# All ten one-hot fields of the first step by products, and GpSimd's gathers of tile n + 2 behind the Gram products of tile n

### Which function is being tuned?

```python
e = jnp.stack([tbl_0[ids[:, 0]], ..., tbl_25[ids[:, 25]]], axis=1)       # 2048 x 26 x 128
combined = jnp.concatenate([e, r_dense_x[:, None, :]], axis=1)           # 2048 x 27 x 128
z = jnp.einsum('bfd,bgd->bfg', combined, combined)[:, triu_i, triu_j]    # 351 pairs
h = jnp.concatenate([z, r_dense_x], axis=1)
h = jnp.maximum(h @ W_top1 + b_top1, 0.0)                                # 479 -> 512
h = jnp.maximum(h @ W_top2 + b_top2, 0.0)                                # 512 -> 256
y = h @ W_top3                                                           # 256 -> 1
```

### Which lines change?

Step 0 gets its fifth unit, (0, 4), in place of the fifth quads of tiles 0 and 1, so GpSimd makes 256 gathers, not 260. The units are made in a new order, in which (0, 4) and (1, 3) now stand ahead of products(0), as do all four quads of tile 1. From tile 2 on, GpSimd waits ahead of a tile's gathers until all four banks of products of the tile two before are done. The rest of the diff takes out the fifth quad's width, slot and count, and lays out the indices without it; every quad now has `QF` = 4 gathers.

```diff
-FIRST_UNITS = 4
-FIRST_NQ = NQ + 1
 RING = 8
-FIRST_ORDER = ((0, 0), (1, 0), (0, 1), (0, 2), (1, 1), (0, 3), (1, 2), (1, 3), (1, 4))
-FIRST_PLACES = (3, 4, 5, 0, 1, 2, 3, 4, 5)
+FIRST_ORDER = ((0, 0), (1, 0), (0, 1), (0, 2), (1, 1), (0, 3), (1, 2), (0, 4), (1, 3), (1, 4))
+FIRST_PLACES = (2, 3, 4, 5, 0, 1, 2, 3, 4, 5)
...
 # GpSimd
             for tile in range(TILES):
                 if tile < 2:
                     pool.wait_ge(idx_in[tile], 16)
-                for k in range(quads_of(tile)):
+                else:
+
+                    pool.wait_ge(gram_done, GBANKS * (tile - 1))
+                for k in range(NQ):
                     gather(tile, k)
...
 # ScalarE, after keep_unit(0, 2), keep_quad(0, 3)
             chunk(7)
             make(0, 3)
             keep_unit(1, 1)
+            keep_quad(1, 0)
+            chunk(8)
             make(1, 2)
             keep_unit(0, 3)
-            keep_quad(0, 4)
-            chunk(8)
-            keep_quad(1, 0)
+            keep_quad(1, 1)
+            chunk(9)
+            make(0, 4)
+            keep_unit(1, 2)
+            keep_quad(1, 2)
             make(1, 3)
-            keep_unit(1, 2)
-            keep_gram(0)
-            chunk(9)
-            keep_quad(1, 1)
+            keep_unit(0, 4)
+            keep_quad(1, 3)
             make(1, 4)
             keep_unit(1, 3)
-            keep_quad(1, 2)
+            keep_gram(0)
             make(2, 0)
             keep_unit(1, 4)
-            keep_quad(1, 3)
-            keep_quad(1, 4)
             keep_gram(1)
...
 # VectorE
             chunk(7)
             makes_of(5, 3, DVE_FILLS)
             makes_of(6, 0, DVE_FILLS)
-            makes_of(7, 0, 2)
+            chunk(8)
+            makes_of(7, 0, 3)
+            chunk(9)
+            makes_of(7, 3, DVE_FILLS)
+            makes_of(8, 0, DVE_FILLS)
+            makes_of(9, 0, 2)
             keep_bank(0, 0)
-            makes_of(7, 2, 4)
+            makes_of(9, 2, 4)
             keep_bank(0, 2)
-            chunk(8)
-            makes_of(7, 4, DVE_FILLS)
-            makes_of(8, 0, 2)
-            chunk(9)
-            makes_of(8, 2, DVE_FILLS)
+            makes_of(9, 4, DVE_FILLS)
...
 # TensorE
             unit(0, 2)
             quad(0, 3)
             unit(1, 1)
+            quad(1, 0)
             unit(0, 3)
-            quad(0, 4)
-            quad(1, 0)
+            quad(1, 1)
             unit(1, 2)
+            quad(1, 2)
+            unit(0, 4)
+            quad(1, 3)
+            unit(1, 3)
             products(0)
-            quad(1, 1)
-            unit(1, 3)
-            quad(1, 2)
             unit(1, 4)
-            quad(1, 3)
-            quad(1, 4)
             products(1)
```

More of the change, by code:

```diff
@@ L46 @@
 PIECES = ((0, OH_P // 16 * 16), (OH_P // 16 * 16, OH_P))
-FIRST_UNITS = 4
-FIRST_NQ = NQ + 1
 RING = 8
-assert UNIT * (UNITS - FIRST_UNITS) <= QF
-FIRST_ORDER = ((0, 0), (1, 0), (0, 1), (0, 2), (1, 1), (0, 3), (1, 2), (1, 3), (1, 4))
-FIRST_PLACES = (3, 4, 5, 0, 1, 2, 3, 4, 5)
+FIRST_ORDER = ((0, 0), (1, 0), (0, 1), (0, 2), (1, 1), (0, 3), (1, 2), (0, 4), (1, 3), (1, 4))
+FIRST_PLACES = (2, 3, 4, 5, 0, 1, 2, 3, 4, 5)
 AHEAD = 4
@@ L75 @@
 assert NF * (NF - 1) // 2 == NF * LAST_D and LAST_N * DB == NF and KZ <= P
-def quads_of(tile):
-    return NQ if tile > 1 else FIRST_NQ
 def quad_at(tile, k):
-    return NQ * tile + min(tile, 2) + k
+    return NQ * tile + k
 def quad_slot(k):
-    return 1 + QF * k if k < NQ else NV + UNIT * FIRST_UNITS
-def quad_width(k):
-    return QF if k < NQ else UNIT * (UNITS - FIRST_UNITS)
+    return 1 + QF * k
 def act_makes(t, h):
@@ L181, in parts_of @@
             return stage[0:OH_P, n % NSTAGE, :], [tab[0:OH_P, n, part].rearrange("p k d -> p (k d)") for part in range(2)]
[L183 to L187, removed]
         def unit_at(t, o):
@@ L277, in gather @@
                     pool.wait_ge(quad_turned, m - RING + 1)
-                for i in range(quad_width(k)):
+                for i in range(QF):
                     f = SLOT_OF[quad_slot(k) + i]
@@ L281, in gather @@
                         out=rows[m % RING][:, i, :], out_offset=None,
-                        in_=gathered[GATHERED.index(f)] if f in GATHERED else oh_tables[OH_FIELDS.index(f)],
+                        in_=gathered[GATHERED.index(f)],
                         in_offset=bass.IndirectOffsetOnAxis(ap=idx[:, m, i:i + 1], axis=0),
@@ L348, in store_tail @@
                 sp.dma_start(out.rearrange("b o -> o b")[:, a:a + TILE], y_sb[HALF_P * u:HALF_P * u + 1, :]).then_inc(y_out, 16)
-            sp.dma_start(idx[:, 0:FIRST_NQ, :], ids_g[:, 0:FIRST_NQ, :]).then_inc(idx_in[0], 16)
+            sp.dma_start(idx[:, 0:NQ, :], ids_g[:, 0:NQ, :]).then_inc(idx_in[0], 16)
             for n in range(AHEAD):
@@ L355, in _ @@
             load_chunk(4)
-            sp.dma_start(idx[:, FIRST_NQ:, :], ids_g[:, FIRST_NQ:, :]).then_inc(idx_in[1], 16)
+            sp.dma_start(idx[:, NQ:, :], ids_g[:, NQ:, :]).then_inc(idx_in[1], 16)
             load_x(0)
@@ L365, in _ @@
             load_chunk(9)
+            load_ids(*FIRST_ORDER[9])
             for dst, src in ((b1_sb, b1), (b2_sb, b2), (w3_sb, w3)):
@@ L433, in keep_quad @@
                 m = quad_at(tile, k)
-                a, b = quad_slot(k), quad_slot(k) + quad_width(k)
+                a, b = quad_slot(k), quad_slot(k) + QF
                 cols = TILE * (tile % 2)
@@ L751, in quad @@
                     pe.wait_ge(quad_kept, m - 1)
-                pe.wait_ge(rows_in[m % RING], rows_loaded(tile, k))
-                for i in range(quad_width(k)):
+                pe.wait_ge(rows_in[m % RING], 16 * QF * (m // RING + 1))
+                for i in range(QF):
                     last = nc.tensor.transpose(ps_t[m % 2][:, i, :], rows[m % RING][:, i, :], ident[:])
@@ L940 @@
     arrays["ids_oh"] = np.ascontiguousarray(np.pad(low, ((0, 0), (0, 0), (0, 0), (0, PITCH - RUN))))
-    quads = [(tile, k) for tile in range(TILES) for k in range(quads_of(tile))]
+    quads = [(tile, k) for tile in range(TILES) for k in range(NQ)]
     arrays["ids_g"] = np.ascontiguousarray(np.stack(
-        [np.pad(ids[TILE * tile:TILE * (tile + 1), list(SLOT_OF[quad_slot(k):quad_slot(k) + quad_width(k)])],
-                ((0, 0), (0, QF - quad_width(k)))) for tile, k in quads], axis=1))
+        [ids[TILE * tile:TILE * (tile + 1), list(SLOT_OF[quad_slot(k):quad_slot(k) + QF])] for tile, k in quads], axis=1))
     x = arrays.pop("r_dense_x").reshape(STEPS, 2, GROUPS, S4, D)
```

### Where does the old version spend its time?

How to read it: one execution, slowest core, us unless ns; L and a number is a source line. 1 busy time by engine, 2 the same in 40 slices (tenths; PEclk the granted TensorE clock), 3 DMA queues, 4 the chain that set the end, 5 groups by cost and what they waited for, 6 DMA issues and landing times.

```text
span 356.5 us, 9628 instructions
## 1 busy us (share of the span) xinstructions
PE 330.5 (93%) x4052; PEld 310.1 (87%) x4052; DVE 224.8 (63%) x345; ACT 152.5 (43%) x267; POOL 249.9 (70%) x267
## 2 busy tenths in 40 slices
PE   0887998999999999999999999999999998979596
PEld 0877997898999999998999999998999988968585
DVE  5899977951769667792959747793859933210010
ACT  5599876682633223332333323323423233233222
POOL 4777777777777777777777777777777777777200
PEclk9999999999999999999999999999999999999899
DMA  6999237741434334341444324342343224334020
GB/s 181 254 250 234 70 85 206 225 114 53 123 98 125 102 94 130 87 134 56 117 110 122 105 70 131 104 134 64 109 118 114 65 58 134 105 81 125 24 74 1
DMA packets 31458, 40.89 MB, mean 115 GB/s; under 512 B 16912, under 2 KB 23904, under 8 KB 31415
## 3 DMA queue, kind: packets, MB, share of 16 engines
q1 hardware_dynamic: 22259, 22.45, 23.0%
q0 software_dynamic: 8320, 17.06, 17.3%
q10 hardware_dynamic: 835, 0.77, 0.8%
HBM read 32.88 MB, written 7.36 MB: 113 GB/s over the span
## 4 chain that ended last, share of the span: by engine, by line
POOL 69%; issue 22%; PE 3%; DMA 3%; ACTq 0%; ACT 0%; POOLq 0%; SPq 0%; DVE 0%
POOL rows L280 69%; PE ps_g L769 1%; DMA idx<-ids_g 1%; DMA turn<-gram 1%; DMA rows<-tbl,idx 1%; PE ps_l L830 1%; DMA z<-turn 0%; PE ps_o L810 0%; PE ps_t L810 0%; ACTq L582 0%; POOLq L102 0%; PE ps_l L839 0%; SPq L337 0%; ACT emb L437 0%; PE ps_t L754 0%
## 5 line engine op out<-in xcount | busy, mean ns | idle before, releaser
L280 POOL DMA_INDIRECT rows<-tbl,idx x260 | 249.0, 958 | 81.8 <-issue 78.6
L606 DVE TENSOR_SCALAR onehot<-ids_b,row_of 125x513 fp32r<-125x513 int16 x284 | 188.6, 741 | 13.6 <-PE ps_o L724 11.0
L724 PE MATMUL ps_o<-onehot,tab 125*128 125x256 f32 x1216 | 153.7, 284 | 1.2 <-DVE onehot L606 0.9
L724 PEld LDWEIGHTS ps_o<-onehot,tab 125*128 125x128 f32 x1216 | 146.5, 189 | 2.0 <-DVE onehot L606 1.1
L624 DVE COPY gram<-ps_g 128x432 f32<-128x432 f32 x32 | 19.4, 607 | 89.8 <-PE ps_g L769 81.7
L430 ACT COPY emb<-ps_o 128x512 f32<-128x512 f32 x39 | 31.1, 798 | 76.2 <-PE ps_o L724 76.1
L769 PEld LDWEIGHTS ps_g<-emb 128*54 128x54 f32 x2048 | 55.1, 132 | 9.3 <-ACT emb L437 4.5
L769 PE MATMUL ps_g<-emb 128*54 128x54 f32 x2048 | 58.7, 217 | 3.6 <-ACT emb L437 3.6
L754 PE MATMUL ps_t<-ident,rows 128*128 128x128 f32 x260 | 38.6, 276 | 9.2 <-DMA rows<-tbl,idx 8.9
L437 ACT COPY emb<-ps_t 128x512 f32<-128x512 f32 (+1 forms) x66 | 43.0, 671 | 5.3 <-PE ps_t L754 5.0
L793 PE MATMUL ps_l<-z,w_sb 117*128 117x256 f32 x168 | 41.0, 379 | 0.0
(11 more groups left out here) (32 smaller groups left out, 89.8 us busy)
## 6 DMA issues: line engine op xcount, KB each, us to landing
turn<-gram SPq DMA_DIRECT2D x62, 91.1 KB
ids_b<-ids_oh SPq DMA_DIRECT2D x35, 129.0 KB, 3.7
stage<-tbl SPq DMA_DIRECT2D x10, 448.0 KB
rows<-tbl,idx POOLq DMA_INDIRECT x260
z<-turn SPq DMA_DIRECT2D x64, 40.5 KB
turn<-gram SPq DMA_DIRECT2D x62, 21.1 KB
xs<-x SPq DMA_DIRECT2D x8, 128.0 KB, 2.2
z<-turn SPq DMA_DIRECT2D x45, 4.5 KB
```

Of the source, the lines that this page charges most:

```text
L280: nc.gpsimd.indirect_dma_start(out=rows[m % RING][:, i, :], out_offset=None, in_=gathered[GATHERED.index(f)] if f in GATHERED else oh_tabl ...
L606: nc.vector.tensor_scalar(onehot[n % BUFS][0:OH_P, 0:FILL].rearrange("p (a b) -> p a b", a=RUNS), ids_b[0:OH_P, ids_at(t, o), :, 0:RUN], r ...
L724: last = nc.tensor.matmul(ps_o[n % 2][:, j, :], tab[0:OH_P, UNIT * o + j, part, h, :], onehot[m % BUFS][0:OH_P, STEP * j:STEP * (j + 1)], ...
```

### How long did it take before?

| | |
|---|---|
| median of 3 runs | 358.93 us (357.26 to 359.31) |
| profiled execution, its time | 358.36 us |
| profiled execution, its span | 356.5 us |
| granted TensorE clock, mean | 0.995 |
| TensorE matmuls busy | 330.5 us (93%) |
| VectorE busy | 224.8 us (63%) |
| ScalarE busy | 152.5 us (43%) |
| GpSimd busy | 249.9 us (70%) |

### What happened to the run time?

Run time went up by 2.4%.

The changed kernel takes 367.67 us median of 10 runs (364.45 to 371.15), the kernel before 358.76 on the same chip: ratio 1.0243, 95% interval 1.0206 to 1.0280, 8.7 us slower by the ratio. Two of the ten runs, at 370.26 and 371.15 us, count as slow ones and stand outside the ratio. The forecast was 367.1 us in a range of 364.5 to 370. The profiled execution took 367.91 us (span 366.1), against 358.36 (356.5) before.

A forecast was written before the change was run, and what follows sets the result against it. GpSimd's gathers were taken to set the end. Tile 2 would start at about 61.3 us, not 53.1, so 358.93 + 8.2 = 367.1 us, range 364.5 to 370.

The forecast's parts named there:

- GpSimd was the bound and had no slack: GpSimd's gathers set the end: 1.2486 us per step, 223 steps from the first gather of tile 2 that can't be shortened.
- the tail stays: At the kernel's end, the stretch from the last gather to the end was to stay as before.
- The end of products(0): Ahead of tile 2's gathers: products(0) end near 61 us, not 49.6, so GpSimd starts tile 2 8.2 us late.
- the later waits would be open: After tile 2: TensorE about 6 us late, products(12) end near 299 us, before tile 14's gathers come up at 301.
- The rival, that TensorE paces the kernel: TensorE, not GpSimd, paces the kernel and its idle time at the end swallows the delay: 359 us; within half a per cent 0.03.
- four gathers fewer: Ahead of tile 2: four gathers removed, about 5 us, helping only if tile 2 may start sooner, which it may not.

### Why was the prediction right, and where a step missed?

**The main cause.** GpSimd's gathers, 1.25 us each and never waiting before, set the end of the kernel, and the change makes them wait for a TensorE that the same change makes late. The first gather of tile 2 moved from 53.0 to 59.3 us because products(0), the Gram products of tile 0, ended at 59.1 and not at 49.6, and four later waits added 3.5 us; the last gather went from 331.5 to 341.2 us, 9.7 later, and the span from 356.5 to 366.1. Three runs part this into its pieces. The wait alone, on the old order, took 358.45 us against 359.05 (0.9991, interval 0.9965 to 1.0018: no difference seen). The fifth unit and the new order without the wait took 362.80 us (1.0090). Both together take 367.67 against 358.76 (1.0243). The wait on top of the new order is thus worth 1.5% or 5.5 us, the larger part, and the new order by itself 0.9%, or 3.2 us.

**That GpSimd was the bound and had no slack: right.** The forecast counted 223 gathers of 1.2486 us from the first of tile 2 to the last. In all eight traces that count, with the later waits added, gives the last gather to 0.1 us. The changed kernel with the wait kept at tile 2 only took 365.54 us and its last gather started at 338.2, where the count gives 338.1. When early weights pushed products(0) by another 5.0 us, the first gather of tile 2 came 5.0 us later too.

**That the tail stays: right.** From the last gather to the end it was 25.0 us before and 24.9 after; in the profiles of the four experiments that kept a wait it was 24.3 to 26.4.

**The end of products(0): right in kind, 1.9 us too late.** The forecast added two units, two quads, a copy and the products on TensorE (60 us), then took VectorE for a little slower and said 61. They ended at 59.1 us. VectorE made eleven fills in 47.2 to 54.5 us, of which the last two belong to a unit behind the products, so the last fill they needed was there at about 53.2 us (an estimate from 0.66 us per fill) and not at 55; TensorE stood for only 0.56 us. The copy of 0.8 us was not waited for: the unit right ahead of the products, (1, 3), belongs to the next step, and (0, 4) was long copied. This term was 8.2 us in the forecast and 6.3 us in the trace.

**That the later waits would be open, with TensorE late by about 6 us: this step failed.** TensorE was late by 9 us. The forecast gave the 6 us without a sum and did not ask what the rows of tile 2, started 6.3 us late, would do to TensorE. They left it idle for 4.39 us at its second quad; its granted clock stood at 0.50 of full, 1.2 GHz, over 75 to 81 us, and one unit took 5.71 us where 4.0 is usual. products(12), forecast for 299, ended at 301.7 us, past the 300.9 at which GpSimd came up for tile 14, and the waits at tiles 8, 10, 12 and 14 were 1.00, 1.04, 1.05 and 1.61 us long, 3.5 us beyond the usual pause of 0.3 us each. The two errors, -1.9 and +3.5, partly cancelled, so the closeness of the total is in part luck: 8.2 us forecast, 8.7 measured by the ratio, 9.6 in the profiled pair. The 3.5 us is also that of one execution. With the wait kept at tile 2 only, which changes nothing up to there, the late rows held TensorE for 1.54 and 1.61 us with the clock at 1.00, and products(12) ended at 299.7 us.

**The rival, that TensorE paces the kernel: false for the changed kernel, true without the wait.** It was priced at 359 us. In the kernel without the wait TensorE does set the end, and the time is 362.80 us, not 359. The trace shows a second loss that the forecast had not seen: the new order puts products(1) closely behind products(0), so the Gram stores of tile 1 follow 1.47 MB of weights in the same queue after 3.6 us instead of 7.0. With the rows there in time, TensorE reached its first layer at 82.0 us and stood 4.62 us, until just after the z of tile 1 had been requested; at half clock its matmuls then took up to 2.90 us for six, not 1.46. In the changed kernel no such pause is seen: the late rows hold TensorE before it comes to this layer, at 87.6 us. Loading the weights early took the pause away (products(2) at 96.2 and not 100.2 us) and made a new one of 2.34 us ahead of products(0), for rows of tile 1; the time, 361.81 us, could not be told from 362.80 (intervals 1.0036 to 1.0180 and 1.0059 to 1.0121), so what the collision is worth is open. That this leaves the rest of the 0.9% to the fifth unit (4.0 us of TensorE's time in place of four gathers) is argued, not shown; no run had the fifth unit in another place in the order.

**That four gathers fewer ("about 5 us") bring nothing with the wait in place: right, and the size a little less.** They let GpSimd come to tile 2 4.2 us earlier (first gather of tile 2 at 48.9 us without the wait, 53.0 before), and the wait takes that and 6.3 us more.

### What carries over to other kernels?

An engine without slack that starts to wait for another takes over the lateness of the other at each wait, as far as it has not taken it over before; before adding such a wait, write down at each one when the releaser ends and when the waiter arrives. Here one of 14 waits was 9.7 us longer than the usual pause and four more 0.7 to 1.3 us, while the same 14 waits in the old order cost nothing. And work taken off the bound engine ahead of a wait is lost: the four gathers saved 4.2 us, and the changed kernel spent them waiting.

A late start also uses up the lead that hides slow transfers. In the changed kernel a gather issued at 68.1 us needed 8.49 us to land instead of the last one's 2.44, and TensorE stood 4.39 us for it.

### What did the runs show of the hardware?

**Gathers beside a large load.** The changed kernel in windows of 4 us. The last three numbers of a line are the granted clock of TensorE (1.00 is full), the share of the time in which the DMA engines were busy, and GB/s.

```profile
52.00:56.00 4.00, 4.00 (x49) 3.87 (x49) 2.50 (x4) 3.43 (x7) 0.00 (x0) 1.00 0.00 0
...
68.00:72.00 4.00, 4.00 (x35) 4.00 (x35) 4.00 (x7) 2.98 (x6) 3.00 (x4) 1.00 0.89 221
72.00:76.00 4.00, 0.32 (x3) 0.11 (x1) 2.38 (x4) 1.13 (x2) 3.09 (x4) 0.80 1.00 281
76.00:80.00 4.00, 3.29 (x16) 3.32 (x17) 1.21 (x2) 0.67 (x1) 3.09 (x4) 0.50 0.61 219
80.00:84.00 4.00, 4.00 (x31) 4.00 (x31) 2.42 (x5) 3.31 (x6) 3.08 (x4) 0.84 0.33 89
```

While GpSimd waits, the DMA engines stand empty (0.00 at 52 to 56 us); then the gathers and the weights come together, the engines are full, and the gather in flight lands 8.49 us after its issue. The Trainium skill, in "DMA: Bandwidth & Descriptors" under "Queues, rings and completion order", says that each DMA engine goes round-robin between the queues that have work, a packet at a time. This trace agrees as far as it goes: the gathers, on a queue of their own (q0), were slowed and not stopped. In each microsecond from 69 to 79, while the weights and the stores of tile 1 moved on q1, between 12 and 104 KB of rows were finished.

**The clock behind a pause.** In the windows above the granted clock falls from 1.00 through 0.80 to 0.50, 1.2 GHz, while TensorE stands for 4.39 us (72.3 to 76.7 us), and after some microseconds of work it is back at 1.00 from 82 us on; the cost beyond the pause is about 2.2 us (1.09 against 0.6 for a quad, 5.71 against 4.0 for the unit behind it). With the early weights a pause of 2.47 us was followed by a unit of 5.58 us. In the kernel with the wait at tile 2 only, pauses of 1.54 and 1.61 us left the clock at 1.00. The Trainium skill, in "TensorE: Matmul & The Clock Gate" under "Part 1: The HAM clock gate", has two levels of the clock, 1.2 and 2.4 GHz, set by how busy TensorE has been. This trace agrees: 0.50 behind the pause of 4.39 us, 1.00 before it and again once TensorE has worked. A wait of a few microseconds can therefore be dearer than its length.

**Spread.** The kernel with the wait at tile 2 only varied by 0.45 us over four runs (365.49 to 365.94), the one with all waits from tile 3 on by 5.4 us (366.38 to 371.77). That every late wait hands a chance delay of TensorE on to GpSimd would explain these two, but the kernel with early weights and no wait at all varied by 5.0 us (360.09 to 365.07), so the cause stays open.
